# Routing and expert stage of a macaron block in one program block, named events in place of the barrier between them

### What does this kernel compute?

```python
x = L0_attn_hidden_states                       # (4, 512, 512) f32
x = x + 0.5 * ffn(layernorm(x), W_gate, b_gate, W_e, b_e)
x = x + attn(layernorm(x), Wqkv, q_ln_w, q_ln_b, k_ln_w, k_ln_b, Wout)
x = x + 0.5 * ffn(layernorm(x), W_gate, b_gate, W_e, b_e)

def ffn(x, W_gate, b_gate, W_e, b_e):           # 8 experts of 512 x 512, the best two of each token
    logits = x @ W_gate + b_gate
    _, top_idx = jax.lax.top_k(logits, 2)
    y_all = jax.nn.relu(jnp.einsum('bsd,edh->bseh', x, W_e) + b_e)
    y = jnp.take_along_axis(y_all, top_idx[..., None], axis=2)
    return y.mean(axis=2)

def attn(...):                                  # 32 heads of 16, clipped qkv, layernorm of q and k
    scores = q @ k.T * 0.25 + alibi, causal     # softmax over 512 keys
    return (probs @ v) @ Wout.T
```

### What was edited?

Routing and the experts behind it are now built into one block, so no barrier stands between them. The expert stage's PE waits for `lists_done` and for all of `w_lo_done` before its first product, its ACT and POOL streams wait for `lists_done`. Routing's POOL stream issues four gathers as soon as `token_of` is there, and expert's POOL stream begins with the fifth; before, routing issued one and the experts the rest. Both stages' PSUM and SBUF names stay as they were, and the last waits on the added rows also stand on SP. In routing 2 the gate's product goes into `t_ps[0]`, a bank that also takes the transposed rows, so every even transpose first waits for the logits to be read out (`lg_out`); and the scratch of the inverse square root (`root`) moves from SBUF into the bank `route_ps`. Blocks are opened with `no_gpsimd_drain=True`, and the barrier after the semaphores are cleared is made of semaphores alone.

```diff
--- before.py
+++ after.py
@@ -128,7 +128,7 @@
 def clear_semaphores(nc):
 
     nc.clear_and_free_semaphores(Memory.sems)
-    nc.all_engine_barrier()
+    nc.all_engine_barrier(sem_only=True)
     Memory.sems = []
 
 
@@ -248,7 +248,7 @@
         ln_chain, qk_chain, passed = m.sem("ln_chain"), m.sem("qk_chain"), m.sem("passed")
 
         w_hi_done, w_lo_done = m.sem("w_hi_done"), m.sem("w_lo_done")
-        block = ctx.enter_context(nc.Block())
+        block = ctx.enter_context(nc.Block(no_gpsimd_drain=True))
 
         def weight_cols(w, s):
             return w[:, :, s * D:(s + 1) * D]
@@ -886,6 +886,8 @@
         self.bias = m.sb("bias", [P, E * D])
         self.bias_loaded = m.sem("bias_loaded")
 
+        self.w_lo_done, self.lists_done = m.sem("w_lo_done"), m.sem("lists_done")
+
     def gather(self, nc, xn_dram, s, xg):
         nc.gpsimd.indirect_dma_start(out=xg, out_offset=None, in_=xn_dram[:, :],
                                      in_offset=bass.IndirectOffsetOnAxis(ap=self.token_of[:, s:s + 1], axis=0)
@@ -909,7 +911,7 @@
     return isinstance(t, int) and t >= limit
 
 
-def route_block(nc, prefix, ex, x_in, xn_dram, acc, w_gate, b_gate, w_e, b_e, o_dram=None, wo_turned=None, w_qkv=None, w_turned=None):
+def route_block(nc, block, prefix, ex, x_in, xn_dram, acc, w_gate, b_gate, w_e, b_e, o_dram=None, wo_turned=None, w_qkv=None, w_turned=None):
 
 
 
@@ -965,9 +967,9 @@
         rest = work[:, TE:2 * TE].rearrange("p (t e) -> p t e", e=E)
         logits = g_ps[:, 0:TE].rearrange("p (t e) -> p t e", e=E)
 
-        lg_ps = route_ps if proj else wq_ps[3]
+        lg_ps = t_ps[0] if proj else wq_ps[3]
         lgT = work[0:E, 0:2 * P]
-        root = m.sb("root", [P, 4])[:, :] if proj else route_ps[:, 0:4]
+        root = route_ps[:, 0:4]
         slot_e = work[:, :].rearrange("p (t k e) -> p t k e", k=2, e=E)
         best = m.sb("best", [P, TILES, 1])
         low = m.sb("low", [P, TILES, 1])
@@ -997,7 +999,7 @@
         begin_f = m.sb("begin_f", [1, TAB, 1])
 
         w_loaded = [m.sem(f"w_loaded{i}") for i in range(WR)]
-        w_hi_done, w_lo_done = m.sem("w_hi_done"), m.sem("w_lo_done")
+        w_hi_done, w_lo_done = m.sem("w_hi_done"), ex.w_lo_done
         g_loaded, bias_loaded = m.sem("g_loaded"), m.sem("bias_loaded")
         zeroed, ident_done, const_done = m.sem("zeroed"), m.sem("ident_done"), m.sem("const_done")
         x_loaded = [m.sem(f"x_loaded{i}") for i in range(XR)]
@@ -1133,7 +1134,11 @@
             for par in range(2):
                 pool.wait_ge(xn_stored[par], 16 * (PAIRS // 2))
             pool.wait_ge(token_done, 1)
-            ex.gather(nc, xn_dram, 0, ex.rows[:, 0, :])
+            for s in range(C):
+                ex.gather(nc, xn_dram, s, ex.rows[:, s, :])
+
+            for i in range(XR):
+                pool.wait_ge(x_stored[i], 16 * (PAIRS // XR))
 
         @block.tensor
         def _(pe):
@@ -1161,6 +1166,8 @@
             def transpose(t):
                 pe.wait_ge(xn_done, t + 1)
                 at_least(pe, copied, t - 1)
+                if proj and t % 2 == 0:
+                    at_least(pe, lg_out, t // 2)
                 transpose4(t_ps[t % 2], xn[t // 2 % 2][:, t % 2, :]).then_inc(tr_done, 1)
 
             def gate(u):
@@ -1414,9 +1421,10 @@
             chain(nc.vector.tensor_reduce(begin_f[:, :, 0], past[:, :, :], X_AXIS, ALU.max))
             chain(nc.vector.scalar_tensor_tensor(ex.before_of[:, :], begin_f[:, :, 0], 16.0, n_ring[0:1, 0:TAB],
                                                  ALU.mult, ALU.add))
-
-
-def expert_block(nc, prefix, ex, xn_dram, acc, spare=None):
+            dve.sem_inc(ex.lists_done, 1)
+
+
+def expert_block(nc, block, prefix, ex, xn_dram, acc, spare=None):
 
     with ExitStack() as ctx:
         m = Memory(nc, ctx, prefix)
@@ -1434,9 +1442,13 @@
         tr_done, hi_done, lo_done, z_done, zb_done, y_done = (
             m.sem(n) for n in ("tr_done", "hi_done", "lo_done", "z_done", "zb_done", "y_done"))
         passed = m.sem("passed")
-        block = ctx.enter_context(nc.Block())
         N = SLOT_TILES
         FIRST = RING
+
+        @block.sync
+        def _(sp):
+            for r in range(RING):
+                sp.wait_ge(added[r], 16 * ((N - 1 - r) // RING + 2))
 
         @block.gpsimd
         def _(pool):
@@ -1445,7 +1457,8 @@
                     pool.wait_ge(tr_done, s - RING + 1)
                 ex.gather(nc, xn_dram, s, xg[s % RING])
 
-            for s in range(1, AHEAD):
+            pool.wait_ge(ex.lists_done, 1)
+            for s in range(C, AHEAD):
                 gather(s)
             for s in range(N):
                 if s + AHEAD < N:
@@ -1477,6 +1490,9 @@
             def step(s, r):
                 if not known(s, N - 1):
                     transpose(s + 1, (r + 1) % RING)
+                if known(s, 0) and s == 0:
+                    pe.wait_ge(ex.lists_done, 1)
+                    pe.wait_ge(ex.w_lo_done, TILES)
                 expert = pe.value_load(ex.expert_of[0:1, bass.ds(s, 1)], min_val=0, max_val=E - 1)
                 pe.wait_ge(lo_done, s + 1)
                 at_least(pe, zb_done, s - 1)
@@ -1491,6 +1507,8 @@
                 act.wait_ge(tr_done, s + 1)
                 at_least(act, z_done, s - 1)
                 nc.scalar.activation(xT_hi[r % 2][:, :], t_ps[r % 2][:, :], ACT.Copy).then_inc(hi_done, 1)
+
+            act.wait_ge(ex.lists_done, 1)
             hi(0, 0)
 
             def step(s, r):
@@ -1539,16 +1557,18 @@
             w_turned = Memory(nc, outer, "wt").sb("w_turned", [P, C, 3 * D])
             with ExitStack() as ctx:
                 ex = Experts(nc, ctx, "ex1")
-                route_block(nc, "route1", ex, flat, xn, acc1, w_gate, b_gate, w_e, b_e, None, wo_turned, w_qkv, w_turned)
-                expert_block(nc, "exp1", ex, xn, acc1, wo_turned[:, 0, :])
+                block = ctx.enter_context(nc.Block(no_gpsimd_drain=True))
+                route_block(nc, block, "route1", ex, flat, xn, acc1, w_gate, b_gate, w_e, b_e, None, wo_turned, w_qkv, w_turned)
+                expert_block(nc, block, "exp1", ex, xn, acc1, wo_turned[:, 0, :])
             clear_semaphores(nc)
             st = Stacks(nc, outer, q_dram, k_dram, bias_dram)
             qkv_block(nc, st, acc1, w_turned, (q_w, q_b, k_w, k_b), bias_const, q_dram, k_dram, v_dram, bias_dram)
             attention_block(nc, st, v_dram, o_dram, w_out, wo_turned)
         with ExitStack() as ctx:
             ex = Experts(nc, ctx, "ex2", wo_turned)
-            route_block(nc, "route2", ex, acc1, xn, acc2, w_gate, b_gate, w_e, b_e, o_dram, wo_turned)
-            expert_block(nc, "exp2", ex, xn, acc2)
+            block = ctx.enter_context(nc.Block(no_gpsimd_drain=True))
+            route_block(nc, block, "route2", ex, acc1, xn, acc2, w_gate, b_gate, w_e, b_e, o_dram, wo_turned)
+            expert_block(nc, block, "exp2", ex, xn, acc2)
 
 
 def bias_rows():
```

### What did one profiled run look like?

How to read it: one execution, slowest core, us unless ns; L and a number is a source line. 1 busy time by engine, 2 the same in 40 slices (tenths; PEclk the granted TensorE clock), 3 DMA queues, 4 the chain that set the end, 5 groups by cost and what they waited for, 6 DMA issues and landing times. The chain is left out here.

```text
span 1027.9 us, 19987 instructions
## 1 busy us (share of the span) xinstructions
PE 858.6 (84%) x6562; PEld 606.2 (59%) x6563; DVE 647.3 (63%) x1290; ACT 449.6 (44%) x834; POOL 350.1 (34%) x338
## 2 busy tenths in 40 slices
PE   3656999981999987689999999999768972899993
PEld 1245888861777766555555555555355642788872
DVE  7965444434989867567777777777248877344431
ACT  3531333322254543527777777777533330233330
POOL 7722777752122222200000000000054421577763
PEclk9886999995999999959999999999979995899997
DMA  9982678762264698656665556662178951578863
GB/s 344 368 298 75 122 147 146 138 112 62 65 197 154 175 221 219 198 135 136 147 135 133 133 144 134 134 134 74 33 246 283 309 192 45 114 147 145 152 112 47
DMA packets 112602, 162.06 MB, mean 158 GB/s; under 512 B 16608, under 2 KB 74080, under 8 KB 112256
## 3 DMA queue, kind: packets, MB, share of 16 engines
q1 hardware_dynamic: 94672, 123.84, 42.0%
q0 software_dynamic: 17856, 37.25, 19.4%
HBM read 97.43 MB, written 67.37 MB: 160 GB/s over the span
## 5 line engine op out<-in xcount | busy, mean ns | idle before, releaser
L829 DVE TENSOR_REDUCE att_part<-att_s_ps 128x2 f32<-128x1024 f32 (+2 forms) x160 | 195.5, 1225 | 63.5 <-PE att_s_ps L677 63.0
L791 ACT ACTIVATE att_prob<-att_st_ps 128x512 f32<-128x512 f32 x320 | 173.7, 595 | 80.2 <-PE att_st_ps L703 80.2
L144 PE MATMUL exp_z_ps<-ex_w_hi,exp_xT_hi 128*128 x312 | 131.9, 423 | 1.7 <-issue 0.8
L146 PE MATMUL exp_z_ps<-ex_w_hi,exp_xT_lo 128*128 x312 | 125.8, 403 | 0.0
L145 PE MATMUL exp_z_ps<-ex_w_lo,exp_xT_hi 128*128 x312 | 125.4, 402 | 0.0
L1500 ACT ACTIVATE exp_y<-exp_y 128x512 f32<-128x512 f32 x72 | 45.5, 632 | 169.6 <-DVE exp_y L1519 169.6
L1507 DVE TENSOR_TENSOR exp_xT_lo<-exp_t_ps,exp_xT_hi 128x512 fp32r<-128x512 f32 x78 | 53.9, 691 | 103.9 <-ACT exp_xT_hi L1493 103.9
L1128 POOL TENSOR_TENSOR ex_w_lo<-ex_w_lo,ex_w_hi 128x1024 fp32r<-128x1024 f32 x32 | 76.3, 2396 | 90.0 <-ACT ex_w_hi L1253 59.4
L716 PE MATMUL att_pv_ps<-att_prob,att_v_sb 128*32 128x256 f32 (+2 forms) x1280 | 101.4, 391 | 1.8 <-ACT att_oT L796 1.8
L641 POOL CAST att_m_parts<-att_part 128x28 fp32r<-128x28 f32 x32 | 6.6, 206 | 272.4 <-DVE att_part L833 272.4
L1519 DVE TENSOR_TENSOR exp_y<-exp_z_ps,ex_bias 128x512 f32<-128x512 f32 x72 | 49.8, 691 | 67.9 <-PE exp_z_ps L146 67.9
(11 more groups left out here) (211 smaller groups left out, 1662.3 us busy)
## 6 DMA issues: line engine op xcount, KB each, us to landing
ex_w_lo<-in_L_ffn_W_e SPq DMA_DIRECT2D x32, 512.0 KB, 7.2
v_vals<-st_vals SPq DMA_DIRECT2D x16, 512.0 KB, 2.9
q_parts<-st_partq SPq DMA_DIRECT2D x32, 256.0 KB, 3.4
k_parts<-st_partk SPq DMA_DIRECT2D x32, 256.0 KB, 3.9
att_v_sb<-v_vals SPq DMA_DIRECT2D x32, 256.0 KB, 3.6
ex_bias<-in_L_attn_hidden_states SPq DMA_DIRECT2D x8, 512.0 KB, 7.6
acc<-ex_bias SPq DMA_DIRECT2D x8, 512.0 KB, 8.7
xn<-ex_rows SPq DMA_DIRECT2D x8, 512.0 KB, 5.6
```

The lines of the kernel that those rows point to most:

```text
L144: nc.tensor.matmul(out, x_hi[:, s], w_hi(c), start=(c == 0), stop=False)
L146: last = nc.tensor.matmul(out, x_lo[:, s], w_hi(c), start=False, stop=(c == C - 1))
L791: nc.scalar.activation(prob[n % 2][:, col:col + 512], st_ps[(e + half) % 3][:, :], ACT.Exp).then_inc(exp_done, 1)
L829: nc.vector.tensor_reduce(out, src, X_AXIS, ALU.max, negate=True).then_inc(red_done, 1)
```

### What were the times without the change?

| what | value |
|---|---|
| median of three runs | 1029.15 us (1027.4 to 1030.22) |
| the profiled execution, its time | 1029.65 us |
| its span in the trace | 1027.9 us |
| PE busy | 858.6 us, 84% |
| DVE busy | 647.3 us, 63% |
| ACT busy | 449.6 us, 44% |
| POOL busy | 350.1 us, 34% |
| PE busy from 900 to 960 us (experts 2) | 60.00 of 60 us |
| PE busy from 800 to 820 us (routing 2) | 18.35 of 20 us |
| PE busy from 80 to 100 us (routing 1 into experts 1) | 14.52 of 20 us, granted clock 0.59 |

### What was predicted before the run?

PE was taken to bound the expert stages and routing 2. Handovers 5.8 us off, plus 3 off at the ends, less 3 lost in routing 2, gave about 6 us off: 1023 us, range 1014 to 1028.5 us.

### Did it help?

The kernel now needs 1.6% less time.

| | before | after |
|---|---|---|
| median of four runs | 1029.36 us (1027.4 to 1030.22) | 1012.83 us (1009.11 to 1014.87) |
| ratio | | 0.9838, 95% interval 0.9806 to 0.987 |
| span of the profiled execution | 1027.9 us | 1007.4 us |

The change took 16.5 us off. The profiled execution after is the fastest of its four, 3.7 us under their median, so its span shows 20.5 us less. Part of that surplus lies in stages that the change leaves alone: from the first operation of qkv to the last of attention it has 495.0 us against 498.2, with more granted clock in one stretch (0.94 against 0.85 in the 60 us that begin 200 us into it).

The account below looks back on a forecast made before the run.

Parts of the forecast that it names:

- Teardown behind the last add: Behind POOL's last add of experts 1 and at the kernel's end, no drains saves 1.5 us each: minus 3 us.
- The handovers: From routing to each expert stage's first product: an earlier second gather brings it forward 2.9 us each, minus 5.8 us.
- The other block ends: At boundaries other than the two behind the experts, going without drains was to save little.
- The gate's product in a bank shared with the transposed rows, in routing 2: Transposes wait about 1.1 us for the logits' read; five pairs lose some 0.95 us: plus 4.7 us, net plus 3.
- That the operations of the inverse square root (`root`) were held by POOL's split of the weights: In routing 2, scratch in PSUM spares DVE 2.32 us beside POOL's split; mostly hidden, the last pair gains about 1.7 us.
- The strongest way to a slower kernel: Drains give nothing, seven logits waits cost 1.5 us each, early gathers give 1 us per handover: 1037 us at worst.

### Why was the prediction wrong?

1013 us lies below the range of 1014 to 1028.5 us; the forecast itself was 1023. The direction was right, and the size was not: one term of the sum was set at a quarter of what it is.

The main cause of the 16.5 us is the drain of POOL at the end of the expert blocks, an instruction that took 6.35 us at each of the two. With that drain alone taken out of the kernel before, one line, the time fell by 13.1 us (1012.87 against 1025.96, ratio 0.9877), and the stretch behind the last add from 9.01 to 2.63 us, the end of the kernel from 8.07 to 1.72. With the whole change in, but the drains put back, also the one behind the first gather, the time was 1029.73 us beside 1028.19 of before, one execution each: no gain.

Point by point:

- **Teardown behind the last add, forecast minus 3 us, measured minus 12.8 in the traces** (9.01 to 2.57 and 8.07 to 1.75). This is the step that failed. The prediction saw 9.0 us of idle time behind POOL's last add of experts 1, laid it to landing, teardown and barriers, and gave 1.5 us to the drain without a row for it. The trace of the kernel before had the row: POOL's queue has a DRAIN of 6.35 us there, from 237.11 to 243.47, and the same at the end of the kernel. The landing was 1.16 us, and all the rest, the barriers with it, 1.5 us. The Trainium skill, in "Perfetto Trace Analysis", section "DMA Instruction — SWDGE (GPSIMD)", says that such an instruction's record ends when its descriptors are made, not when the data has moved. The traces agree: the record of that add is 1.57 us long, and the add landed 2.7 us after its start.
- **The handovers, forecast minus 5.8 us for two, measured minus 5.5** (from `token_of` to the experts' first product, 10.00 to 7.13 and 9.80 to 7.16). Right in size, and the way was as told: the first two gathers 1.36 us apart, rows at PE 3.6 us after the second one's issue. Only its reason was half told. The second gather was said to wait for the barrier, but what the barrier waited for last was a drain of POOL of 3.87 us, which ended at 90.35, while the lists were done by 89.29; with the stages merged and a drain behind the first gather the handovers are 10.12 and 9.73 us. The early gathers alone are worth 1.3 and 1.1 us of the gain.
- **The other block ends, forecast "little", measured nothing.** POOL's drains there were short, 1.38 us behind qkv and 0.35 behind attention, and with them gone the idle time to the next stage's first operation is 2.64 us against 2.56 and 2.87 against 2.79.
- **The gate's product in a bank shared with the transposed rows, in routing 2, forecast plus 4.7 us, less 1.7.** The wait costs what was forecast: PE stands 1.12 us before its transposes and a pair takes 11.43 us, not 10.47, which is 0.96 us. But it counts in four intervals between gates, 3.8 us, and the ends of the loop give back more than the 1.7 us: the first interval went from 12.3 to 11.4 us and the last from 6.42 to 5.0. That this comes from the root's operations, which POOL's split no longer holds, is likely but was not tested apart from the bank. Over the whole routing 2 the four programs with the bank shared average 102.5 us and the four without 102.0: plus 0.5 us, not plus 3.
- **That the operations of the inverse square root (`root`) were held by POOL's split of the weights** was right: 18.5 us of lengthened operations before, none after. Each lengthened one ended with the split beside it. The Trainium skill says in "GPSIMD Engine Reference", section "Specifications", that GpSimd shares its SBUF interfaces with VectorE, with contention for VectorE instructions in a 2-port perf mode or with two SBUF inputs. The trace agrees for seven of the nine: the same operation took 2.32 us with both inputs in SBUF and 0.17 us with one in PSUM, both beside a split. The other two, of 1.62 and 0.62 us, have one input in SBUF; whether they ran in such a mode no row shows.

The terms as measured, 12.8 + 5.5 - 0.5 = 17.8 us, stand beside a measured 16.5 us whose runs spread by 5 us.

The strongest way to a slower kernel that was written down had drains that give nothing; they gave the most.

What stays open: the drain's price is not simply the count of DMAs since the last drain. In the merged program with drains only at the blocks' ends, 84 DMAs of POOL (78 indirect, 6 small) had been issued since the last drain and it cost 4.15 us; with 77 indirect ones, in two programs, it cost 6.35. No count alone gives that order, and no run tells what makes the longer row cheaper. Nor is every drain of POOL of this kind: with the block-end drains away, the ones at the clearing of the semaphores and in the full barrier behind it took 0.17 and 0.05 us, though 77 indirect DMAs had been issued since the last long one. So the full barrier cost nothing that shows; what tells the two kinds apart no run shows.

### What carries over to other kernels?

Where GpSimd issues indirect DMAs, look at the end of each block for the time between its last DMA and the next operation of any engine. A timeline shows it as idle; look in GpSimd's own queue for a DRAIN and read its length before you estimate what it is worth. If every DMA has a semaphore that is waited for, as here, the block can be left without the drain; that one line was worth 13.1 us, and with every drain kept the merged stages gained nothing that shows (1029.73 us beside 1028.19). Before a bank is shared between two users, write down in which order the engine that empties it works: here a read of 0.45 us stood behind another operation of ACT and lengthened each pair in the middle of the loop by 0.96 us, which only the gain beside it made up for.

### What did the runs show of the hardware?

A drain of GpSimd cost 0.63 us where 7 indirect DMAs had been issued since the drain before, and 6.35 us where it was 77, though in both cases the last of them had landed before it began. By these two that is 0.08 us for each indirect DMA (an estimate, (6.35 - 0.63) / 70). A drain added in the middle of the expert stage, behind 70 of them, ran 5.96 us past the end of the last add's record (the add landed within them), near what that estimate gives (5.8), but one behind 84 DMAs took 4.15 us, which it does not fit. Behind one gather, with six small DMAs before it, the drain took 3.87 us, from before the gather's record to 2.6 us behind its end; the gather landed 2.3 us behind that end. A DVE operation on 128x2 elements with both inputs in SBUF took 2.32 us beside a GpSimd operation of 2.37 us and ended with it, and 0.17 us with one input in PSUM beside a GpSimd operation of 2.38 us.
